# Maxima placed one word tile later, rows stored one tile sooner, and dense sums begun while the last group is being sorted

### What does this kernel compute?

```python
# layer 0: maximum over the neighbours (0 where a row has none)
m  = max over j with adj[i, j] != 0 of x[j]
x1 = layernorm(x + m)
# layer 1: two graph layers with sums over the neighbours
A = adj as float32
def layer(h, w_self, w_neigh):
    return relu(h @ w_self.T + (A @ h) @ w_neigh.T)
out = layernorm(x1 + layer(layer(x1, ws0, wn0), ws1, wn1))
```

### What was edited?

In the sweep every maximum but the first is placed one word tile later, after that tile's share of the sorting, and the store of a group's rows is issued after tile 1 instead of tile 2. At the hand-over the last group's sort and the maximum 3 of the group before it move from the end of the sweep to behind the first two openings; the steps that follow move about one unit later. The dense sums of parts 0 and 3 use banks 0, 1, 4 and 5, those of part 2 banks 2, 3, 6 and 7, and TensorE waits for the sorting's banks only where part 2 starts. Steps can also stand between the tiles of a unit.

```diff
+        SUM_BANKS = ((0, 1, 4, 5), (2, 3, 6, 7))
-        def multiply_units(pe, layer, steps):
+        def multiply_units(pe, layer, steps, part_starts=lambda part: None):
...
-                while steps and steps[0][0] <= n:
-                    _, what, *of = steps.pop(0)
-                    what(*of)
...
+                if first:
+                    part_starts(part)
                 for k in range(ST):
+                    while steps and steps[0][0] <= n + k / ST:
+                        _, what, *of = steps.pop(0)
+                        what(*of)
...
-                                bank[half * SB + g][:, :], feat[:, u * ST + k, :],
+                                bank[SUM_BANKS[half][g]][:, :], feat[:, u * ST + k, :],
...
                     for t in range(ST):
-                        if late is not None and t in (0, 2):
-                            place_max(late, 2 + t // 2)
-                        if late is not None and 3 <= t <= 5:
-                            place_max(late, 2 + t)
-                        if reduced is not None and t == 7:
-                            place_max(reduced, 0)
-                            place_max(reduced, 1)
...
-                        if late is not None and t == 2:
-                            place_max(late, 4)
+                        if late is not None and t <= 6:
+                            place_max(late, 1 + t)
+                        if reduced is not None and t == 7:
+                            place_max(reduced, 0)
                         words(u, t)
...
-                place_max(BEFORE, 2)
-                count(LAST)
-                place_max(BEFORE, 3)
-                spread_ranks(LAST, 0)
-                sort_lists(LAST)
-                spread_ranks(LAST, 1)
-
+                def second_banks_free(part):
+                    if part == 2:
+                        pe.wait_ge(lists_ready, NG)
+                        pe.wait_ge(rank_rows_read, 2 * NG)
+                        pe.wait_ge(max_read, NG)
                 pe.wait_ge(words_t_read, NT)
-                pe.wait_ge(lists_ready, NG)
-                pe.wait_ge(rank_rows_read, 2 * NG)
-                multiply_units(pe, "a", [(place, place_max, BEFORE, s) for place, s in ((1, 4), (1, 5), (2, 6), (2, 7))]
-                               + [(place, place_max, LAST, s) for s, place in enumerate((5, 6, 7, 8, 9, 9, 10, 10))])
+                pe.wait_ge(words_read, NT)
+                multiply_units(pe, "a", [(0.3, place_max, BEFORE, 1), (0.6, place_max, BEFORE, 2), (1, count, LAST), (2, spread_ranks, LAST, 0),
+                                         (2, sort_lists, LAST), (2.3, spread_ranks, LAST, 1), (2.4, place_max, BEFORE, 3)]
+                               + [(place, place_max, BEFORE, 4 + n) for n, place in enumerate((2.8, 3.2, 3.7, 4.1))]
+                               + [(place, place_max, LAST, s) for s, place in enumerate((5, 6, 6.9, 7.7, 8.5, 9.2, 9.7, 10.2))], second_banks_free)
...
-                        if t == 2 and stored is not None:
+                        if t == 1 and stored is not None:
                             store_x1(stored)
...
-                        if t == ST - 1:
+                        if t == ST - 1 and u < NG - 1:
                             sort_started(u)
...
-                        if u >= 1 and t >= 4:
+                        if u >= 1 and t >= 4 and (u, t) != (NG - 1, ST - 1):
                             reduce_max(u - 1, t - 4)
...
-                hots(LAST, HOTS, ST)
-                keep_ranks(LAST, 0)
-                keep_lists(LAST)
-                keep_ranks(LAST, 1)
-
...
                 open_units(dve, "a", 0, (
-                    (0.1, reduce_max, BEFORE, 4), (0.5, reduce_max, BEFORE, 5), (1, reduce_max, BEFORE, 6), (1.4, reduce_max, BEFORE, 7),
-                    (2.1, take_moments, BEFORE), (3, scale_rows, BEFORE))
-                    + tuple((place, reduce_max, LAST, s) for s, place in enumerate((4.1, 5.2, 6.1, 7.1, 7.9, 8.6, 9.2, 9.7)))
-                    + ((9.9, place_slots, dve, v, 0), (10.1, take_moments, LAST), (11, scale_rows, LAST)) + gathered_steps)
+                    (2, sort_started, LAST), (2.1, reduce_max, BEFORE, 3), (3, hots, LAST, HOTS, ST), (3, keep_ranks, LAST, 0), (3, keep_lists, LAST),
+                    (3, keep_ranks, LAST, 1), (3.1, reduce_max, BEFORE, 4), (3.5, reduce_max, BEFORE, 5), (3.9, reduce_max, BEFORE, 6),
+                    (4.4, reduce_max, BEFORE, 7), (5, take_moments, BEFORE), (5.6, scale_rows, BEFORE))
+                    + tuple((place, reduce_max, LAST, s) for s, place in enumerate((5.7, 6.4, 7.3, 8.1, 8.9, 9.6, 10.1, 10.6)))
+                    + ((11, place_slots, dve, v, 0), (11.3, take_moments, LAST), (12, scale_rows, LAST))
+                    + tuple((place, reduce_sum, dve, v, 0, s) for s, place in enumerate((14.7, 15.9, 16.7, 17.7, 18.6, 19.3, 20, 20.5))))
```

More of the change, by code:

```diff
@@ L225, in sums_of @@
             g = b // BPB
-            return bank[HALF[layer][part] * SB + g][:, :].rearrange("p (b w h) -> p b w h", b=BPB, h=2)[:, b % BPB, :, :]
+            return bank[SUM_BANKS[HALF[layer][part]][g]][:, :].rearrange("p (b w h) -> p b w h", b=BPB, h=2)[:, b % BPB, :, :]
         def take_sums(eng, layer, part, evacuate):
@@ L1020, in _ @@
                 dve.wait_ge(deg_ready, NT)
-                gathered_steps = tuple(
-                    (place, reduce_sum, dve, v, 0, s) for s, place in enumerate((13.5, 14.7, 15.8, 16.8, 17.7, 18.4, 19.1, 19.6)))
                 open_units(dve, "a", 0, (
-                    (0.1, reduce_max, BEFORE, 4), (0.5, reduce_max, BEFORE, 5), (1, reduce_max, BEFORE, 6), (1.4, reduce_max, BEFORE, 7),
-                    (2.1, take_moments, BEFORE), (3, scale_rows, BEFORE))
-                    + tuple((place, reduce_max, LAST, s) for s, place in enumerate((4.1, 5.2, 6.1, 7.1, 7.9, 8.6, 9.2, 9.7)))
-                    + ((9.9, place_slots, dve, v, 0), (10.1, take_moments, LAST), (11, scale_rows, LAST)) + gathered_steps)
+                    (2, sort_started, LAST), (2.1, reduce_max, BEFORE, 3), (3, hots, LAST, HOTS, ST), (3, keep_ranks, LAST, 0), (3, keep_lists, LAST),
[4 more added lines that the diff above has]
+                    + tuple((place, reduce_sum, dve, v, 0, s) for s, place in enumerate((14.7, 15.9, 16.7, 17.7, 18.6, 19.3, 20, 20.5))))
                 dve.wait_ge(sums_read_a["a"], SB)
```

### Where does the old version spend its time?

One profiled execution on the slowest core, in us unless ns is written; L12 is line 12 of the kernel. 1 busy time (PEld: TensorE's weight loads), 2 busy tenths in 40 slices (PEclk: granted clock), 3 DMA queues, 4 the chain that ended last, 5 costly groups with the idle time before them and its releaser, 6 DMA issues. The chain is left out here.

```text
span 1905.4 us, 33179 instructions
## 1 busy us (share of the span) xinstructions
PE 1434.0 (75%) x12040; PEld 852.3 (45%) x12048; DVE 1067.6 (56%) x3208; ACT 709.0 (37%) x1266; POOL 969.2 (51%) x992
## 2 busy tenths in 40 slices
PE   4776776756567665583579979998798799999962
PEld 3444554545455453452334434443454344444431
DVE  3476878778687786877445344321343554244235
ACT  6988697665867667672000000000121000000016
POOL 1037577574765747567546117710574376476002
PEclk9867777767878676776689989999799899999985
DMA  8989999797988979783211002100443121121014
GB/s 356 419 351 397 383 401 399 286 355 283 398 344 315 371 290 374 300 355 112 57 39 39 12 19 49 50 18 3 93 116 90 34 48 41 39 49 49 4 39 138
DMA packets 101249, 357.96 MB, mean 188 GB/s; under 512 B 34912, under 2 KB 68448, under 8 KB 84704
## 3 DMA queue, kind: packets, MB, share of 16 engines
q1 hardware_dynamic: 61504, 285.75, 38.2%
q0 software_dynamic: 31264, 65.86, 11.7%
q10 hardware_dynamic: 8320, 4.19, 0.7%
HBM read 340.79 MB, written 14.94 MB: 187 GB/s over the span
## 5 line engine op out<-in xcount | busy, mean ns | idle before, releaser
L730 POOL DMA_INDIRECT sb_gathered<-in_x,sb_lists x584 | 605.1, 1036 | 430.6 <-issue 356.9
L666 ACT ACTIVATE sb_deg_junk<-sb_adj_rows,sb_deg_bias 128x1024 fp8e4<-128x1024 int32 x512 | 581.1, 1137 | 42.8 <-DMA sb_adj_rows<-in_adj 26.5
L210 PE MATMUL ps_bank<-sb_adj_rows,sb_feat_hi 128*128 128x512 fp8e4 x1536 | 402.1, 385 | 55.6 <-DVE sb_adj_rows L174 41.3
L514 PE MATMUL ps_bank<-sb_adj_rows,sb_row_pack 128*128 128x342 fp8e4 (+1 forms) x1536 | 323.7, 371 | 106.6 <-DMA sb_adj_rows<-in_adj 84.8
L210 PE MATMUL ps_bank<-sb_adj_rows,sb_feat_lo 128*128 128x512 fp8e4 x1536 | 399.5, 383 | 0.0
L174 DVE TENSOR_SCALAR sb_adj_rows<-sb_adj_t_bits 128x1024 uint16<-128x1024 uint16 x384 | 140.5, 432 | 310.5 <-PE ps_bank L210 304.6
L514 PEld LDWEIGHTS ps_bank<-sb_adj_rows,sb_row_pack 128*128 128x128 bf16 x1536 | 165.7, 113 | 219.9 <-issue 111.0
L210 PEld LDWEIGHTS ps_bank<-sb_adj_rows,sb_feat_hi 128*128 128x128 f16 x1536 | 151.2, 99 | 241.3 <-issue 49.9
L586 PE MATMUL ps_bank<-sb_max_part,sb_sum_nat 128*128 128x128 bf16 x1536 | 136.1, 267 | 157.6 <-DVEq L942 125.2
L210 PEld LDWEIGHTS ps_bank<-sb_adj_rows,sb_feat_lo 128*128 128x128 f16 x1536 | 151.9, 99 | 186.0 <-issue 8.5
L312 POOL DMA_INDIRECT sb_gathered<-layer_out,sb_sum_at x146 | 148.9, 1020 | 128.7 <-issue 122.9
(11 more groups left out here) (200 smaller groups left out, 1317.1 us busy)
## 6 DMA issues: line engine op xcount, KB each, us to landing
sb_adj_rows<-in_adj SPq DMA_DIRECT2D x128, 2048.0 KB, 14.3
sb_gathered<-in_x,sb_lists POOLq DMA_INDIRECT x584, 7.0
sb_x1c<-layer_out SPq DMA_DIRECT2D x32, 256.0 KB, 2.8
layer_out<-sb_m_nat ACTq DMA_DIRECT2D x8, 512.0 KB
out<-sb_hid POOLq DMA_DIRECT2D x16, 256.0 KB, 2.7
sb_gathered<-layer_out,sb_sum_at POOLq DMA_INDIRECT x146, 2.7
sb_gathered<-hidden_product,sb_sum_at POOLq DMA_INDIRECT x146, 2.6
sb_feat_hi<-in_x SPq DMA_DIRECT2D x8, 256.0 KB, 13.3
```

The source lines that it names most:

```text
L210: last = nc.tensor.matmul(bank[half * SB + g][:, :], feat[:, u * ST + k, :], open_bits[n % OB][:, k, BPB * g:BPB * (g + 1), :].bitcast(fp8 ...
L514: return nc.tensor.matmul(pw[t % WORD_BANKS][:, 0:held], row_pack[:, k, :], by_column[:, k * RN:k * RN + held, 0], start=(k == 0), stop=(k ...
L666: a(nc.scalar.activation(deg_junk[c % 2][:, :], adj_rows[t % 2][:, c * DP:(c + 1) * DP], ACT.Square, bias=deg_bias[:, :], accum_out=deg_pa ...
L730: pool.indirect_dma_start(gathered[0:rows, G_AT[s] + n, :], None, x, bass.IndirectOffsetOnAxis(ap=lists[par][0:rows, s, k:k + 1], axis=0), ...
```

### What were the times without the change?

| what | before |
|---|---|
| median of three runs | 1908.12 us (1907.25 to 1916.28) |
| the profiled execution | 1907.03 us, span 1905.4 us |
| busy, share of the span: TensorE, VectorE, GpSimd, ScalarE | 75%, 56%, 51%, 37% |
| 270 to 680 us (sweep): TensorE, VectorE, GpSimd busy | 259.83, 327.00, 277.25 us of 410 |
| 680 to 870 us (sweep): the same | 123.26, 142.44, 117.27 us of 190 |
| 870 to 960 us (hand-over): TensorE, VectorE busy | 40.71, 61.44 us of 90 |
| one opening, L174 | 432 ns |

### Faster or slower?

The kernel now needs 4.6% less time.

| | before | after |
|---|---|---|
| median | 1908.97 us (1907.25 to 1916.28, 4 runs) | 1822.11 us (1818.49 to 1823.88, 4 runs) |
| profiled execution, its span | 1907.03 us, 1905.4 us | 1823.88 us, 1822.3 us |
| last scaling of the sweep on VectorE ends | 893.4 us | 866.0 us |
| first dense matmul | 935.5 us | 869.4 us |
| first turning of the gathered sums (end of the dense units) | 1329.0 us | 1245.5 us |

The ratio is 0.9536, 95% interval 0.9507 to 0.9564, so the kernel is 4.6% faster, 86.9 us. The two profiled executions differ by 83.1 us in span, and the three marks split that: 27.4 us are there when the sweep's last scaling ends, another 38.7 us at the first dense matmul, another 17.4 us at the end of the dense units. From there to the end both kernels need the same, 576.4 and 576.8 us.

A forecast was written before the change was run, and what follows sets the result against it. The prediction took VectorE to set the pace in the sweep and the dense sums to fill TensorE after the hand-over. It summed 1908 - 36 - 33 to about 1839 us, with 1812 to 1872 us as the range.

The forecast's parts named there:

- the sweep's term: Sweep over the adjacency: most of VectorE's 37.5 us of waiting for the store goes, counted as 36 us off.
- the hand-over's: From the sweep to the dense sums: two units opened before the last group's sorting, counted as 33 us off.
- VectorE sets the sweep's pace: Sweep, 270 to 900 us: VectorE never waits for word tiles, but 37.5 us for the store, five times.
- One more tile, about 13 us, covers what the store lacked: Sweep: the store had 40 us free and VectorE still waited 8.6 us; another tile, about 13 us, covers that.
- 36 us of it stay: Sweep: of VectorE's 37.5 us of waiting for the store, 36 us enter the sum as gain.
- a way to the other side: Last lists delay gathers and wait for gathered rows regrows by the store's gain: near 1920 us; slower had chance 0.04.
- The later maxima shorten TensorE's waits: Sweep: maxima placed later shorten TensorE's waits, which matters little while VectorE leads; no size given.
- The first unit begins 38 us sooner: Hand-over: after eight openings, 3.5 us, the first dense unit could begin near 897 us, 38 us sooner.
- Of these, 33 us are left: Hand-over: sorting, maxima and openings share VectorE and the last lists come later, so 33 us are counted.
- The last lists come some 12 us later: After the sweep: the last group's lists come some 12 us later than in the kernel before.
- The dense sums fill TensorE: Dense sums after the hand-over: they fill TensorE, so the gain there reaches the kernel's end.

### Why was the prediction right, and where its steps were off?

Main cause: some 59 of the 87 us come from the hand-over. With it alone the kernel took 1848.1 us against 1907.4 us. Two things make it up. The dense sums begin 3.4 us after VectorE's last scaling of the sweep instead of 42.1 us, which is worth 39 us. And the stretch of dense sums is itself 17 us shorter, 21 us with the hand-over alone, because TensorE's waits for openings in it fell from 28.7 us to 7.2 us. That hangs on TensorE taking the sorting's steps inside a unit: with those steps put back to the borders of the units, the start as early as ever, the kernel took 1860.1 us, 38.0 us more than the whole change. The remaining 28.6 us come from the sweep, where VectorE's wait for the store of the previous rows went: with both changes of the sweep alone the kernel took 1881.5 us against 1910.1 us.

The predicted 1839 us with the range 1812 to 1872 us held the 1822.1 us, but the sum was 17 us off: the sweep's term was 7 to 9 us too large, the hand-over's 23 to 26 us too small, and that the two partly cancel is luck.

- *VectorE sets the sweep's pace, so its wait for the store, 37.5 us, is worth its time.* Right. The store moved alone brought 32.6 us, while TensorE's waits for maxima rose to 118.6 us and cost nothing.
- *One more tile, about 13 us, covers what the store lacked.* It did, and by more than that: issued one tile sooner, the store landed after 15.4 us instead of some 48 us, for it fell into a lull of the loads (below). The prediction didn't foresee that.
- *36 us of it stay.* Too much: 27.4 us by the end of VectorE's last scaling, 28.6 us by the time of the kernel with both changes of the sweep. VectorE, rid of the store, stood 14.3 us for gathered rows at other maxima of a group than the first, where it had stood 3.4 us. The prediction named such a return as a way to the other side, and left it out of the sum.
- *The later maxima shorten TensorE's waits, which matters little while VectorE leads.* Wrong as it was put. Alone they brought 20.3 us (1887.1 us against 1907.4 us): the store was issued some 45 us instead of 40 us before VectorE came to the buffer, and the five waits for it fell from 37.5 us to 11.9 us. The likely way is that TensorE, which no longer stood at the maxima ahead of tile 2, was through that tile sooner, and ScalarE, which stores after it, too. Beside the moved store, which removes the same wait, they brought nothing (1881.5 us with both, 1877.4 us with the store alone), and TensorE's waits only moved from the maxima to the sorting, 163 us with and without them.
- *The first unit begins 38 us sooner against the sweep's end.* Right: 38.7 us.
- *Of these, 33 us are left, for sorting, maxima and openings share VectorE.* This is the step that failed in size, and its sign: 5 us were taken off where some 17 to 21 us had to be added. The kernel before was itself slow there: its first three units stood 24 to 26 us apart, VectorE waiting 16.6 and 17.9 us for TensorE at a unit's end, then TensorE 6.7 and 6.5 us for VectorE. The rows showed the third unit at 985.7 us, 50 us after the first, where two units of 16 us make 32 us; the prediction quoted them and didn't ask what the 18 us were. The dense stretch of the kernel after takes 376.1 us instead of 393.5 us, although more of the sorting now runs in it.
- *The last lists come some 12 us later after the sweep.* They do, 43.9 us after the last scaling instead of 30.8 us, and it cost nothing: within the dense units VectorE waited 0.2 us for the gathered rows of the first sums, before not at all, and behind them 24.3 us instead of 23.8 us.
- *The dense sums fill TensorE, so that the gain reaches the end.* Right: the dense units end 83.5 us sooner, and the profiled execution is 83.1 us shorter.

### What carries over to other kernels?

Where two engines work in turn, the place of a step in the order can cost more than the step itself, here 38.0 us: put a step where its input is just ready, in the middle of a long run of matmuls if need be, not at the run's end, or each engine waits for the other's border. When two changes remove the same wait, measure each alone and both together; 32.6 and 20.3 us made 28.6 us. When a wait goes, look which wait of that engine comes next in the same stretch, and take it off the sum beforehand; here 10.9 of 37.5 us came back. And ask what the old order loses by its own waits before taking time off for the new one.

### What did the runs show of the hardware?

The store of 512 KB takes very different times. In the kernel after with only the store put back behind tile 2, the stretch from 680 to 745 us has this issue (KB, then us to landing):

```profile
layer_out<-sb_m_nat ACTq DMA_DIRECT2D x1, 512.0 KB, 48.2
```

and in the kernel after itself, issued after tile 1, from 655 to 735 us:

```profile
layer_out<-sb_m_nat ACTq DMA_DIRECT2D x1, 512.0 KB, 15.4
```

The stretches of the kernel after around that store (busy us and instructions of TensorE, its weight loads, VectorE, ScalarE and GpSimd, then granted clock, DMA share, GB/s) show a lull, in which TensorE waits 8.6 us for VectorE at the sorting and the queue of the loads waits for TensorE, up to 16.6 us at a time:

```profile
655.00:665.00 10.00, 4.71 (x92) 3.42 (x90) 8.76 (x28) 8.16 (x14) 7.56 (x9) 0.69 1.01 404
665.00:675.00 10.00, 2.56 (x72) 2.27 (x73) 8.46 (x24) 2.81 (x6) 5.79 (x6) 0.50 0.62 208
675.00:685.00 10.00, 10.00 (x161) 8.09 (x158) 8.83 (x29) 2.60 (x4) 0.00 (x0) 0.96 0.45 162
685.00:695.00 10.00, 9.53 (x157) 7.31 (x156) 8.69 (x28) 9.53 (x18) 6.67 (x7) 1.00 1.01 424
```

Issued at 657.7 us, the store landed at 673 us, in the lull. With the store put back after tile 2 the lull lies ahead of the issue at 688.2 us, and the loads are back:

```profile
675.00:685.00 10.00, 8.02 (x149) 7.07 (x150) 8.41 (x22) 0.00 (x0) 0.54 (x1) 0.63 0.06 16
685.00:695.00 10.00, 10.00 (x169) 7.87 (x168) 8.72 (x33) 6.71 (x12) 3.20 (x3) 1.00 0.89 353
695.00:705.00 10.00, 7.82 (x129) 6.17 (x126) 8.76 (x26) 9.52 (x18) 7.71 (x8) 1.00 1.01 417
```

So one tile earlier was worth more than a tile's time: the buffer had 21 us more than in the kernel before, and the store needed 33 us less. No run changed the loads alone, but the one store of the kernel after shows what they did to it. From 665 to 667 us, beside the loads, it moved 40 packets, the loads 41 and the gathers 38; from 669 to 671 us, with 5 packets of the loads left, it moved 449. With the store put back, from 710 to 720 us, the loads moved 231 packets, the gathers 231 and the store 232, but 3.49, 0.48 and 0.12 MB: beside the loads the queues get equal counts of packets, and the store's are small. The Trainium skill, "DMA: Bandwidth & Descriptors", section "Queues, rings and completion order", says that each DMA engine goes round the queues that have work, one packet at a time; the equal counts agree with it.

TensorE also ran slower for a while behind its waits for an opening. In the kernel before its granted clock was 0.50, the level of 1.2 GHz, from 985.7 to 990.7 us, behind the wait of 6.54 us, and 1.00, the level of 2.4 GHz, from 992 to 999 us; four matmuls lay about 1.7 us apart there, later 0.86 us. Behind the waits ahead of its first and second unit it was 0.50 from 936 to 940 us and 0.53 from 961.1 to 964.1 us; in the kernel after, behind its two waits, 0.52 from 869.5 to 874 us and 0.50 from 963.5 to 968 us.
